# Query jobs 2 and 3 with weights stationary and joined columns streamed

### Which function is being tuned?

```python
def _L0_xattn_ref(hidden_q, kv_c, Wq, w_kc_q, w_kc_kv, W_qr, W_kr, Wo):
    q_hk = (hidden_q @ Wq.T).reshape(b, s, H, K)
    q_big = jnp.einsum('bshk,hkq->bshq', q_hk, w_kc_q)
    kv_rope = kv_c * cos[None] + _rotate_half(kv_c) * sin[None]
    q_r = jnp.einsum('bshq,hqr->bhsr', q_big, W_qr)
    k_r = jnp.einsum('bld,hdr->bhlr', kv_rope, W_kr)
    scores = jnp.einsum('bhsr,bhlr->bhsl', q_r, k_r)
    attn = jax.nn.softmax(scores, axis=-1)
    ctx_c = jnp.einsum('bhsl,bld->bhsd', attn, kv_rope)
    ctx_lat = jnp.einsum('bhsd,hkd->bshk', ctx_c, w_kc_kv)
    out = ctx_lat.reshape(b, s, H * K) @ Wo.T
    return out
...
x = x + _L0_xattn_ref(_layernorm(x, axis=-1), ctx_512, ...)
```

### What does the change do?

Jobs 2 and 3 take the weights as the stationary side, in two halves of 128 input columns, and stream the 64 joined columns of a head. The result then has the input columns on the partitions, as `to_query` wants it. Their copies to `query_rows` and their transposes are gone, and ScalarE copies them from PSUM to `to_query` as soon as the job is done. The counts of later waits on `job_copied` are lowered by two. Jobs 0 and 1 are as before.

```diff
 SETUP = (("job", 0), ("job", 1), ("turn_job", 0), ("turn", 0), ("turn_job", 1), ("queries", 0), ("job", 2), ("max", 0), ("max", 1), ("queries", 1),
-         ("max", 2), ("job", 3), ("max", 3), ("turn_job", 2), ("max", 4), ("turn_job", 3), ("max", 5), ("queries", 2), ("max", 6), ("max", 7),
+         ("max", 2), ("job", 3), ("max", 3), ("max", 4), ("max", 5), ("queries", 2), ("max", 6), ("max", 7),
...
+TURNED_JOBS = 2
...
-            DESTS += [query_rows[:, 2 * n:2 * n + 2, :] for n in range(FILLS)]
+            DESTS += [query_rows[:, 2 * n:2 * n + 2, :] for n in range(TURNED_JOBS)] + [None] * (FILLS - TURNED_JOBS)
...
             def copy_to_query(n):
 
-                act.wait_ge(to_query_turned, n + 1)
+                act.wait_ge(job_ready, TO_QUERY + n + 1)
...
             query_copy(1)
-            job(TO_QUERY + 2)
-            job(TO_QUERY + 3)
             copy_to_query(2)
             copy_to_query(3)
...
-                for i in range(2):
-                    for e in range(2):
-                        last = pe.matmul(bank[JOB_BANK[TO_QUERY + n]][both_rows(e), D * i:D * i + D], kc_kr[:, HH * e + 2 * n + i, :],
-                                         wq[:, 2 * (2 * n + i) + e, :], start=True, stop=True)
+                if n < TURNED_JOBS:
+                    for i in range(2):
+                        for e in range(2):
+                            last = pe.matmul(bank[JOB_BANK[TO_QUERY + n]][both_rows(e), D * i:D * i + D], kc_kr[:, HH * e + 2 * n + i, :],
+                                             wq[:, 2 * (2 * n + i) + e, :], start=True, stop=True)
+                    last.then_inc(job_ready, 1)
+                    return
+                for c in range(2):
+                    for i in range(2):
+                        for e in range(2):
+                            at = P * (2 * c + i) + DC * e
+                            last = pe.matmul(bank[JOB_BANK[TO_QUERY + n]][:, at:at + DC], wq[:, 2 * (2 * n + i) + e, P * c:P * c + P],
+                                             kc_kr[:, HH * e + 2 * n + i, :], start=True, stop=True)
                 last.then_inc(job_ready, 1)
...
-                pe.wait_ge(job_copied, TO_OUT + n - 1)
+                pe.wait_ge(job_copied, TO_OUT + n - 1 - (FILLS - TURNED_JOBS))
```

More of the change, by code:

```diff
@@ L1484, in score @@
                     pe.wait_ge(keys_copied, 2)
-                    pe.wait_ge(job_copied, JOBS)
+                    pe.wait_ge(job_copied, JOBS - (FILLS - TURNED_JOBS))
                 parts = [(out[both_rows(c), :], slice(P * t + DC * c, P * t + DC * c + DC)) for c in range(2)] if rows(t) == P else [(out, tile_keys)]
```

### What does the profiler show before the change?

How to read it: one execution, slowest core, us unless ns; L and a number is a source line. 1 busy time by engine, 2 the same in 40 slices (tenths; PEclk the granted TensorE clock), 3 DMA queues, 4 the chain that set the end, 5 groups by cost and what they waited for, 6 DMA issues and landing times.

```text
span 263.1 us, 4289 instructions; the slowest of 8 cores (258.6 to 263.1 us)
## 1 busy us (share of the span) xinstructions
PE 245.4 (93%) x1683; PEld 139.4 (53%) x1683; DVE 162.7 (62%) x263; ACT 124.4 (47%) x246; POOL 107.4 (41%) x68
## 2 busy tenths in 40 slices
PE   7599899999999999999999999999997898789895
PEld 3486554544443444444446544655876486365443
DVE  0146479657649787687873966878454736563253
ACT  1015442684466645575442765645523563343330
POOL 9001128959960899119999510000042006003232
PEclk9856999999999999999999999999999999998888
DMA  7999998696001000199700000000000000000001
GB/s 187 253 314 300 317 299 170 167 287 156 2 1 31 2 0 2 26 284 314 233 2 0 0 2 1 0 2 1 0 2 0 0 2 0 0 2 0 1 0 40
DMA packets 8379, 22.40 MB, mean 85 GB/s; under 512 B 2384, under 2 KB 3928, under 8 KB 7720
## 3 DMA queue, kind: packets, MB, share of 16 engines
q1 hardware_dynamic: 8360, 22.14, 29.8%
HBM read 19.48 MB, written 0.26 MB: 75 GB/s over the span
## 4 chain that ended last, share of the span: by engine, by line
PE 83%; DMA 6%; ACT 4%; DVE 4%; issue 1%; SPq 1%; DVEq 0%
PE v_bank L1509 13%; PE s_bank L1488 9%; PE s_bank L1494 8%; PE m_bank L1458 6%; PE v_bank L1523 4%; DMA shared<-in_qk 4%; PE m_bank L1775 4%; PE w_bank L1554 2%; DMA keys<-keys 2%; PE m_bank L1461 2%; PE m_bank L1374 1%; PE m_bank L1679 1%; PE m_bank L1360 1%; PE w_bank L1543 1%; PE w_bank L1700 1%; PE m_bank L1700 1%
## 5 line engine op out<-in xcount | busy, mean ns | idle before, releaser
L1040 DVE TENSOR_REDUCE maxes<-m_bank 128x1 f32<-128x801 f32 (+1 forms) x64 | 61.7, 986 | 26.3 <-PE m_bank L1458 21.7
L707 POOL TENSOR_TENSOR shared<-shared 128x1024 f32<-128x1024 f32 x24 | 57.0, 2377 | 27.2 <-ACT shared L842 24.2
L842 ACT ACTIVATE shared<-s_bank 128x512 f32<-128x512 f32 (+1 forms) x78 | 45.5, 597 | 39.3 <-PE s_bank L1494 39.3
L1488 PE MATMUL s_bank<-q_both,keys 128*64 128x512 f16 (+1 forms) x200 | 40.4, 385 | 0.8 <-ACT shared L844 0.5
L1509 PE MATMUL v_bank<-shared,kv_area 128*64 128x512 f32 (+1 forms) x156 | 40.1, 593 | 0.0
L1494 PE MATMUL s_bank<-q_shift,keys 65*64 65x512 f16 (+1 forms) x200 | 39.9, 381 | 0.0
L717 POOL TENSOR_TENSOR x_res<-x_res,turned_area 128x256 f32<-128x256 f32 x4 | 3.8, 952 | 80.4 <-DVE queries_area L210 80.4
L1458 PE MATMUL m_bank<-keys,q_both 128*64 128x512 f16 x192 | 24.4, 334 | 0.0
L1488 PEld LDWEIGHTS s_bank<-q_both,keys 128*64 128x64 f16 (+1 forms) x200 | 11.6, 108 | 24.2 <-issue 10.9
L1092 DVE TENSOR_TENSOR shared<-shared 128x512 f32<-128x512 f32 (+1 forms) x24 | 16.5, 689 | 6.5 <-ACT shared L844 5.5
L1494 PEld LDWEIGHTS s_bank<-q_shift,keys 65*64 65x64 f16 (+1 forms) x200 | 11.7, 109 | 13.5 <-issue 10.7
(11 more groups left out here) (305 smaller groups left out, 388.4 us busy)
## 6 DMA issues: line engine op xcount, KB each, us to landing
wo<-in_wo SPq DMA_DIRECT2D x2, 2048.0 KB, 9.9
shared<-in_qk SPq DMA_DIRECT2D x4, 576.0 KB, 7.8
shared<-in_wq SPq DMA_DIRECT2D x4, 512.0 KB, 15.0
rope<-in_w SPq DMA_DIRECT2D x2, 1024.0 KB, 9.8
rope<-in_experts SPq DMA_DIRECT2D x1, 2048.0 KB, 17.0
rope<-in_ctx SPq DMA_DIRECT2D x4, 384.0 KB
q_both<-q_hi SPq DMA_DIRECT2D x8, 128.0 KB, 5.6
keys<-keys SPq DMA_DIRECT2D x4, 200.1 KB, 2.7
```

Of the source, the lines that this page charges most:

```text
L707: pool.tensor_tensor(sums[b % 2][:, :, :], before[:, :, :], probs[k % RING][:, :, :], ALU.add).then_inc(sum_added[b % 2], 1)
L842: act.activation(probs[k % RING][0:rows(t), half, :], s_bank[u % 2][0:rows(t), :], ACT.Exp).then_inc(exp_done, 1)
L1040: dve.tensor_reduce(maxes[:, g, part:part + 1], m_bank[k][:, 0:end - first], AX.X, ALU.max).then_inc(max_taken, 1)
L1488: pe.matmul(part, k_both[b][:, keys_at], unit_queries(q_both, b, u), start=True, stop=False)
```

### How long did it take before?

| | |
|---|---|
| median of 3 runs | 263.64 us (263.58 to 263.92) |
| the profiled execution | 264.91 us |
| its span on the slowest core (core 3) | 263.1 us |
| spans of the 8 cores | 258.6 to 263.1 us |
| TensorE busy | 245.4 us, 93% |
| VectorE busy | 162.7 us, 62% |
| ScalarE busy | 124.4 us, 47% |
| GpSimd busy | 107.4 us, 41% |
| granted TensorE clock, 13.8 to 24.4 us | 0.50 (1.2 GHz) |
| granted TensorE clock, 24.4 to 80 us | 1.00 (2.4 GHz) |

### What did the forecast say?

First-batch setup was taken as bound by waits from the shifted keys' DMA to TensorE and VectorE's alternating banks, then mostly TensorE. Removed transposes outweigh longer job 3: 263.64 - 0.24 = 263.4 us, range 262.8 to 264.0.

### Faster or slower?

The kernel now needs 1.0% more time.

| | before | after |
|---|---|---|
| median | 263.61 us (6 runs, 263.15 to 263.92) | 265.93 us (6 runs, 264.64 to 267.27) |
| ratio | | 1.0104, 95% interval 1.0081 to 1.0128 |
| the profiled execution | 264.91 us | 265.84 us |
| its span on the slowest core | 263.1 us (core 3) | 263.9 us (core 7) |
| TensorE busy | 245.4 us x1683 | 242.9 us x1691 |

What follows compares the result with a forecast made beforehand.

Steps and rivals of the forecast that it cites:

- the price of a job: Query jobs 2 and 3 on TensorE: 0.08 us an instruction, so 1.3 us a job, 0.3 us more than before.
- Job 2 vanishing in the wait for the keys: First batch's setup on TensorE: job 2's extra 0.3 us are hidden by waiting for the shifted keys, over at 32.66 us.
- What the transposes are worth: Ahead of the sixth maximum: of about 1.2 us removed, 0.9 becomes waiting; gain capped at half a microsecond.
- The way to the other side: Job 3: 128-column loads not hidden, 0.14 us an instruction, 1.2 us more, total 264.3 us; slower by over 0.2%: 0.12.

### Why was the prediction wrong?

The change made the kernel 2.3 us slower (265.93 against 263.61 us; ratio of the comparison 1.0104, 1.0081 to 1.0128). The prediction was 263.4 us, a quarter of a microsecond faster.

**Main cause.** In their new form query jobs 2 and 3 are sixteen float32 instructions of 128 stationary and 64 streamed columns, and take 1.83 and 1.93 us instead of 1.01. Both jobs lie on TensorE's path from the first queries product to the first score of batch 0. On a core whose keys have landed in time this path grew from 25.74 to 27.37 us, by 1.63 us, when the form alone was changed and the transposes were kept; that kernel was 0.69% slower (0.51 to 0.88%), the whole change 0.76% (0.32 to 1.20%) in the same comparison. The removal of the transposes alone, with the jobs in their old form, gave back 0.42 us on the path and no difference that the time can show (ratio 0.9989, 0.9955 to 1.0022). In the profile before, six of the eight cores waited 0.30 to 1.31 us for their keys, and on them the form adds less. The time is that of the slowest core, though, and that is mostly one that starts late: in the kernel without the transposes the four cores that started last had their keys after 2.7 to 2.8 us and waited for nothing. That the slowest core pays nearly the whole 1.63 us is concluded from this and from the 0.69%; no profile of the kernel before has a core that starts as late.

**The step that failed: the price of a job.** The prediction took 0.08 us for an instruction, between rows of 0.14 and 0.04 us, and 1.3 us for a job, 0.3 more than before. Measured were 0.11 to 0.12 us and 1.83 to 1.93 us, 0.8 to 0.9 more. The mistake was to interpolate by streamed columns between two rows of different stationary width. With the streamed columns doubled to 128 and the instructions halved, a job took 0.99 to 1.09 us: the time of an instruction hardly changed with its streamed columns, and that of the job almost halved with its loads. The row of 0.14 us, with 128 stationary columns, was the nearer one. A nearer one still stood in the trace of the kernel before: four instructions of 128 stationary and 8 streamed columns in 0.51 us, 0.13 us each, which gives 2.0 us for a job of sixteen, and shows that fewer streamed columns don't make such an instruction cheaper. The Trainium skill, in "TensorE: Matmul & The Clock Gate", section "LDWEIGHTS (loading the stationary operand)", gives a load in ns as its columns divided by 1.2; for 128 columns that is an estimate of 107 ns, or 1.7 us for sixteen, and the traces agree within a seventh with 114 to 121 ns an instruction. The old form was cheap for another reason: eight instructions of 64 stationary and 256 streamed columns took 1.01 us where the queries product, eight of 128 and 256, takes 1.93 us. The single records of that trace start in pairs, 0.007 us apart, the pairs 0.22 us apart: the two column halves of a job ran side by side. The new form gives that up too.

**Job 2 vanishing in the wait for the keys.** It was said that the 0.3 us of job 2 are lost in that wait. This can hold only where the keys are late. On the slowest core of the profile before TensorE waited 1.0 us for them, enough for job 2's real 0.8 us, and the path to the first score was 26.85 us. But this was one core: another of the same execution took up the third maximum right behind the queries product, with no wait, and had 25.74 us. After the change no core in two profiles waits for the keys, and the value is 26.9 to 27.0 us wherever the clock is full. That this is so near the 26.85 us of the one core is chance: with keys as late as there (5.3 us from issue to landing) the kernel after would still have waited some 0.4 us, by an estimate from the two timelines, but on its eight cores they took 2.7 to 5.1 us, against 3.1 to 5.8 us in the profile before. The prediction read one core and called its slack that of the kernel.

**What the transposes are worth.** The prediction said that the removal can give half a microsecond at most, because the sixth maximum needs a bank that VectorE frees only with the fourth, and that the rest of the removed 1.2 us becomes waiting. This was right: with the jobs in their old form the removal gave 0.42 us, and TensorE then waits 0.91 us (old jobs) or 1.08 us (new jobs) for VectorE.

**What was not seen: the half clock.** That new wait isn't free. On three of eight cores in the first profile after the change and one of eight in another, TensorE's granted clock fell from 1.00 to 0.50 (2.4 to 1.2 GHz) right behind the wait and stayed there for about 3.4 us; the third queries product took 3.46 us on such a core instead of 1.99, and the first score came 1.74 us later. With unused transposes put into the wait, as many as were taken out, no core of the profile had it, all took 27.37 to 27.45 us, and the kernel was as slow as with the change alone (ratio 1.0071 against 1.0076): they cost every core 0.47 us against the cores of the kernel after that keep their clock, and about as much was won on the slowest core by keeping it. So the half clock is not the main part. An estimate of it is 264.73 - (264.65 - 0.47) = 0.55 us of the 2.2 us in that comparison; what the path at full clock (1.17 us) leaves of the 2.2 and 2.3 us of the two comparisons gives 1.0 to 1.15 us, at most half. As far as the profiles show, it takes both halves of the change: the old jobs without transposes (a wait of 0.91 us) and the new jobs with them (no such wait) showed it on none of their eight profiled cores. It doesn't hit every core, but the time is that of the slowest of eight. The runs of the kernel after spread over 2.6 us where those of the kernel before spread over 0.8 in the same comparison, which fits; on another chip the kernel before spread over 3.4 us, so the spread alone shows nothing. The same page of the Trainium skill, in its section "What's actually happening", says that the throttled state is the default and activity releases it. The traces agree in that the fall comes behind a wait of 1.08 us and not in the kernel where that wait is filled; waits of 0.91 and 0.95 us in two other kernels brought none.

**The way to the other side.** The prediction named it: weight loads of 128 columns that don't hide behind 64 streamed ones, 0.14 us an instruction, 264.3 us, with a chance of 0.12 for all that is slower. The mechanism was the one that happened, but it was counted for job 3 alone: with 0.9 us more in job 3, 0.8 in job 2 and the half clock on some cores the time went past the whole range. The shares of the three in the 2.3 us of the medians can't be split exactly, since the start of the stretch varies by over 3 us between cores and the slowest core isn't the same in every run. On a core whose keys are early it is 26.91 - 25.74 = 1.17 us for form and removal, and 1.74 us more with the half clock.

### What carries over to other kernels?

Which operand is stationary is a choice of how many loads stand ahead of how many streamed columns: with up to 128 streamed columns count instructions times the price of a load of that width (with 256 an instruction took 0.24 us here, twice as much), and take the price from a row with the same stationary width, not from one between two widths. Here turning a product round to save eight transposes (1.2 us) doubled its instructions and cost 1.7 us. Before work is removed from an engine ask what bounds the next instruction behind it; here another engine did, so that two thirds of the removed time became a wait, and a wait on TensorE can, as on 4 of 16 cores here, cost the clock of what follows. Slack read on the slowest core of one execution is not slack on the others.

### What did the runs show of the hardware that was not expected?

- A float32 instruction with 128 stationary columns took 0.13 us with 8 streamed columns (four in a row, the filling of the engine included), 0.11 to 0.12 us with 64 and 0.12 to 0.14 us with 128, at a granted clock of 1.00.
- A wait of 1.08 us on TensorE, behind sixteen instructions of 64 streamed columns, was met by a granted clock of 0.50 on 4 of 16 cores in two profiles of the same kernel. A wait of 0.91 to 0.95 us behind eight instructions of 128 or 256 streamed columns was not, on 16 cores of two profiles. Whether the shape of the instructions or the 0.13 to 0.17 us more of waiting makes that difference wasn't tried.
- In one profile of the kernel before and in that of the kernel with the new form and the transposes, two cores of one die ended at a granted clock of 0.81, and took 3.3 us more from the first score to the end (210.2 against 206.85 us). It isn't tied to the change.
